# Transformer block on one core: batches 0 and 1 and their first score units taken first in the per-engine order, with small moves of q/k work

### Which function is being tuned?

```python
B, S, C, H = 8, 128, 256, 16; D = 16; HID = 4 * C
ada = (silu(cond) @ Wada.T + bada).reshape(B, 1, 6, C)
gamma1, gamma2, scale1, scale2, shift1, shift2 = [ada[:, :, i, :] for i in range(6)]
def attn(xin):
    q, k, v = split_heads(xin @ Wqkv.T + qkv_bias)              # 16 heads of 16
    qn = q / max(norm(q), 1e-12) * exp(min(scale_mul_log, log(100)))
    kn = k / max(norm(k), 1e-12)
    p = softmax(einsum('bhqd,bhkd->bhqk', qn, kn) + attn_bias)
    return einsum('bhqk,bhkd->bhqd', p, v) @ Wproj.T + bproj
x = x + attn(layernorm(x) * (scale1 + 1) + shift1) * gamma1
h = gelu_tanh((layernorm(x) * (scale2 + 1) + shift2) @ Wfc1.T + bfc1)
x = x + (h @ Wfc2.T + bfc2) * gamma2
```

### What does the change do?

The five lists are reordered: steps of batches 0 and 1, and what the first three units need, stand ahead of those of the later batches. QK_GROUPS gives batch 1 a group of its own, so that GpSimd need not have the sums of batch 2 to norm batch 1, and batches 6 and 7 become a pair. DUP_DVE = 0 moves the second copies of the low half of batch 0 from DVE to GpSimd, which made them for all other batches already. No computation changes; the number of fills stays.

```diff
-QK_GROUPS = ((0,), (1, 2), (3, 4), (5, 6), (7,))
+QK_GROUPS = ((0,), (1,), (2, 3), (4, 5), (6, 7))
-DUP_DVE = 1
+DUP_DVE = 0
 PLAN = {
     "PE": """
-        fill:0 ada:0 flip_x:0 fill:1 fill:2 vb:0 qk:0 flip_x:1 fill:3 fill:4 fill:5 fill:6 v:0 qk:1 flip_x:2
-        ada:1 ada:2 v:1 ada:3 fill:7 flip_x:3 qk:2 v:2 qk:3 flip_x:4 ada:4 qk:4 scores:0 scores:1 v:3 fill:8
-        fill:9 fill:10 fill:11 scores:2 scores:3 flip_x:5 values:0 qk:5 values:1 v:4 scores:4 scores:5 values:2
+        ada:0 flip_x:0 fill:0 qk:0 flip_x:1 fill:1 fill:2 qk:1 v:0 vb:0 ada:1 ada:2 fill:3 fill:4 fill:5
+        flip_x:2 ada:3 fill:6 fill:7 v:1 qk:2 scores:0 scores:1 ada:4 flip_x:3 fill:8 scores:2 fill:9 fill:10
+        v:2 qk:3 v:3 values:0 scores:3 flip_x:4 scores:4 values:1 qk:4 fill:11 scores:5 flip_x:5 values:2 qk:5
...
     "ACT": """
-        modulate1:0 modulate1:1 square:0 read_v:0 modulate1:2 square:1 read_v:1 modulate1:3 hi_k:0 hi_q:0
-        read_v:2 square:2 modulate1:4 square:3 exp:0 p_hi:0 exp:1 p_hi:1 read_v:3 hi_q:1 hi_k:1 hi_k:2 hi_q:2
-        modulate1:5 square:4 exp:2 exp:3 p_hi:2 p_hi:3 square:5 exp:4 p_hi:4 exp:5 p_hi:5 read_v:4 hi_k:3 hi_q:3
+        modulate1:0 square:0 modulate1:1 hi_q:0 hi_k:0 square:1 read_v:0 modulate1:2 read_v:1 hi_q:1 hi_k:1
+        exp:0 p_hi:0 exp:1 p_hi:1 square:2 modulate1:3 exp:2 p_hi:2 read_v:2 read_v:3 square:3 modulate1:4 exp:3
+        p_hi:3 exp:4 p_hi:4 square:4 modulate1:5 exp:5 p_hi:5 hi_q:2 hi_k:2 hi_k:3 square:5 hi_q:3 read_v:4
...
     "DVE": """
-        stats1:0 silu:0 norm1:0 stats1:1 ada:0 bias:0 stats1:2 norm1:1 vb:0 stats1:3 stats1:4 read_qk:0 norm1:2
-        norm1:3 sums:0 norm1:4 norm1:5 norm1:6 read_qk:1 norm1:7 qk_norm:0 sums:1 read_qk:2 lo:0 dup:0 sums:2
-        read_qk:3 ada:1 sums:3 max:0 max:1 read_qk:4 p_lo:0 p_lo:1 max:2 lo:1 max:3 sums:4 lo:2 o:0 p_lo:2
+        silu:0 stats1:0 norm1:0 ada:0 stats1:1 bias:0 stats1:2 norm1:1 stats1:3 read_qk:0 norm1:2 sums:0
+        qk_norm:0 read_qk:1 vb:0 lo:0 sums:1 stats1:4 norm1:3 norm1:4 norm1:5 max:0 max:1 lo:1 p_lo:0 read_qk:2
+        max:2 p_lo:1 ada:1 norm1:6 norm1:7 p_lo:2 sums:2 read_qk:3 max:3 sums:3 max:4 o:0 p_lo:3 read_qk:4 max:5
...
     "POOL": """
-        rstd1:0 rstd1:1 rstd1:2 rstd1:3 rstd1:4 v_parts:0 v_parts:1 v_parts:2 qk_norm:1 xg1:0 unit:1 xg1:1 xg1:2
-        unit:2 v_parts:3 dup:1 xg1:3 xg1:4 xg1:5 dup:2 xg1:6 qk_norm:2 xg1:7 unit:3 unit:4 v_parts:4 dup:3 dup:4
+        rstd1:0 rstd1:1 rstd1:2 rstd1:3 dup:0 qk_norm:1 unit:1 rstd1:4 v_parts:0 dup:1 v_parts:1 xg1:0 xg1:1
+        v_parts:2 xg1:2 v_parts:3 qk_norm:2 xg1:3 unit:2 unit:3 xg1:4 xg1:5 xg1:6 dup:2 dup:3 qk_norm:3 unit:4
...
     "SP": """
-        flip_q:0 flip_k:0 flip_p:0 flip_p:1 flip_q:1 flip_k:1 flip_q:2 flip_p:2 flip_p:3 flip_k:2 flip_p:4
+        flip_q:0 flip_k:0 flip_k:1 flip_p:0 flip_p:1 flip_q:1 flip_p:2 flip_p:3 flip_p:4 flip_p:5 flip_q:2
```

More of the change, by code:

```diff
@@ L89 @@
     "PE": """
-        fill:0 ada:0 flip_x:0 fill:1 fill:2 vb:0 qk:0 flip_x:1 fill:3 fill:4 fill:5 fill:6 v:0 qk:1 flip_x:2
-        ada:1 ada:2 v:1 ada:3 fill:7 flip_x:3 qk:2 v:2 qk:3 flip_x:4 ada:4 qk:4 scores:0 scores:1 v:3 fill:8
-        fill:9 fill:10 fill:11 scores:2 scores:3 flip_x:5 values:0 qk:5 values:1 v:4 scores:4 scores:5 values:2
-        values:3 scores:6 flip_x:6 scores:7 qk:6 scores:8 values:4 values:5 flip_o:0 scores:9 proj:0 v:5
-        scores:10 values:6 values:7 scores:11 flip_x1:0 values:8 flip_o:1 scores:12 flip_x:7 values:9 proj:1
@@ L95 @@
[L95 to L104, removed]
@@ L105 @@
-        flip_h2:5 values:27 fc2:32 fc2:33 fc1:40 fc1:41 fc2:34 fc2:35 flip_o:6 fc1:42 values:28 values:29 fc1:43
+        ada:0 flip_x:0 fill:0 qk:0 flip_x:1 fill:1 fill:2 qk:1 v:0 vb:0 ada:1 ada:2 fill:3 fill:4 fill:5
+        flip_x:2 ada:3 fill:6 fill:7 v:1 qk:2 scores:0 scores:1 ada:4 flip_x:3 fill:8 scores:2 fill:9 fill:10
+        v:2 qk:3 v:3 values:0 scores:3 flip_x:4 scores:4 values:1 qk:4 fill:11 scores:5 flip_x:5 values:2 qk:5
+        values:3 scores:6 scores:7 v:4 values:4 values:5 flip_x:6 qk:6 flip_o:0 scores:8 proj:0 scores:9
@@ new lines @@
+        values:6 v:5 values:7 scores:10 flip_x:7 scores:11 flip_x1:0 qk:7 values:8 flip_o:1 values:9 scores:12
+        scores:13 flip_h2:0 proj:1 v:6 values:10 values:11 fc1:0 scores:14 fc1:1 flip_x1:1 fc1:2 fc1:3 scores:15
+        fc1:4 values:12 fc1:5 flip_o:2 scores:16 fc1:6 v:7 values:13 fc1:7 scores:17 values:14 proj:2 scores:18
+        values:15 fc2:0 fc2:1 fc2:2 flip_h2:1 fc2:3 values:16 fc1:8 scores:19 flip_x1:2 fc1:9 fc1:10 scores:20
+        fc1:11 fc1:12 fc2:4 fc1:13 flip_o:3 fc1:14 values:17 fc2:5 fc2:6 fc2:7 fc1:15 flip_h2:2 proj:3 fc2:8
@@ new lines @@
+        scores:21 scores:22 flip_x1:3 values:18 values:19 fc1:16 fc1:17 fc2:9 fc1:18 fc2:10 fc2:11 fc1:19 fc1:20
+        fc2:12 values:20 fc1:21 flip_h2:3 fc1:22 scores:23 scores:24 fc1:23 fc1:24 values:21 flip_o:4 fc1:25
+        fc1:26 fc2:13 fc2:14 fc2:15 values:22 fc1:27 proj:4 fc2:16 scores:25 scores:26 fc2:17 flip_x1:4 fc1:28
+        fc1:29 fc2:18 fc2:19 fc1:30 fc2:20 fc1:31 scores:27 fc2:21 flip_h2:4 values:23 fc2:22 fc2:23 fc1:32
+        fc1:33 values:24 fc2:24 fc2:25 flip_o:5 fc1:34 scores:28 scores:29 fc1:35 proj:5 values:25 fc2:26 fc2:27
@@ L106 @@
+        fc2:28 fc2:29 flip_x1:5 fc1:36 fc1:37 values:26 fc2:30 fc2:31 fc1:38 fc1:39 scores:30 scores:31
+        flip_h2:5 values:27 fc2:32 fc2:33 fc1:40 fc1:41 fc2:34 flip_o:6 fc1:42 fc2:35 values:28 values:29 fc1:43
         proj:6 fc2:36 fc2:37 flip_x1:6 fc1:44 fc2:38 fc1:45 fc2:39 fc1:46 fc1:47 values:30 fc2:40 values:31
@@ L108 @@
         fc1:50 flip_x1:7 fc1:51 fc1:52 fc2:50 fc2:51 fc2:52 fc1:53 fc1:54 flip_h2:7 fc1:55 fc2:53 fc2:54 fc1:56
-        fc2:55 fc1:57 fc1:58 fc2:56 fc1:59 fc1:60 fc2:57 fc1:61 fc1:62 fc2:58 fc2:59 fc1:63 fc2:60 fc2:61 fc2:62
+        fc1:57 fc2:55 fc1:58 fc1:59 fc2:56 fc1:60 fc1:61 fc2:57 fc1:62 fc1:63 fc2:58 fc2:59 fc2:60 fc2:61 fc2:62
         fc2:63""",
     "ACT": """
-        modulate1:0 modulate1:1 square:0 read_v:0 modulate1:2 square:1 read_v:1 modulate1:3 hi_k:0 hi_q:0
-        read_v:2 square:2 modulate1:4 square:3 exp:0 p_hi:0 exp:1 p_hi:1 read_v:3 hi_q:1 hi_k:1 hi_k:2 hi_q:2
@@ L124 @@
-        exp:30 u:40 u:41 p_hi:30 tanh:9 read_o:6 u:42 exp:31 u:43 p_hi:31 read_x1:6 u:44 tanh:10 u:45 u:46 u:47
+        modulate1:0 square:0 modulate1:1 hi_q:0 hi_k:0 square:1 read_v:0 modulate1:2 read_v:1 hi_q:1 hi_k:1
+        exp:0 p_hi:0 exp:1 p_hi:1 square:2 modulate1:3 exp:2 p_hi:2 read_v:2 read_v:3 square:3 modulate1:4 exp:3
+        p_hi:3 exp:4 p_hi:4 square:4 modulate1:5 exp:5 p_hi:5 hi_q:2 hi_k:2 hi_k:3 square:5 hi_q:3 read_v:4
+        exp:6 modulate1:6 p_hi:6 exp:7 p_hi:7 read_o:0 square:6 exp:8 hi_k:4 p_hi:8 hi_q:4 exp:9 read_v:5 p_hi:9
@@ new lines @@
+        hi_k:5 modulate1:7 hi_q:5 exp:10 read_x1:0 p_hi:10 exp:11 p_hi:11 read_o:1 square:7 modulate2:0 exp:12
+        p_hi:12 exp:13 read_v:6 u:0 p_hi:13 u:1 exp:14 u:2 p_hi:14 u:3 read_x1:1 u:4 exp:15 read_o:2 u:5 p_hi:15
+        tanh:0 hi_k:6 exp:16 u:6 p_hi:16 u:7 hi_q:6 exp:17 hi_q:7 p_hi:17 read_v:7 exp:18 modulate2:1 p_hi:18
+        hi_k:7 u:8 tanh:1 read_x1:2 u:9 u:10 exp:19 u:11 p_hi:19 u:12 exp:20 read_o:3 u:13 u:14 p_hi:20 tanh:2
+        u:15 modulate2:2 read_x1:3 tanh:3 u:16 exp:21 u:17 p_hi:21 u:18 exp:22 u:19 p_hi:22 u:20 u:21
@@ L125 @@
+        modulate2:3 u:22 tanh:4 u:23 u:24 exp:23 read_o:4 exp:24 u:25 u:26 p_hi:23 p_hi:24 u:27 tanh:5 read_x1:4
+        exp:25 u:28 p_hi:25 u:29 u:30 exp:26 u:31 tanh:6 modulate2:4 exp:27 u:32 p_hi:26 p_hi:27 u:33 read_o:5
+        u:34 tanh:7 u:35 exp:28 p_hi:28 exp:29 read_x1:5 p_hi:29 u:36 u:37 tanh:8 u:38 u:39 modulate2:5 exp:30
+        u:40 u:41 p_hi:30 read_o:6 u:42 tanh:9 exp:31 u:43 p_hi:31 read_x1:6 u:44 tanh:10 u:45 u:46 u:47
         modulate2:6 tanh:11 read_o:7 gelu:48 gelu:49 gelu:50 read_x1:7 gelu:51 gelu:52 gelu:53 gelu:54
@@ L127 @@
     "DVE": """
-        stats1:0 silu:0 norm1:0 stats1:1 ada:0 bias:0 stats1:2 norm1:1 vb:0 stats1:3 stats1:4 read_qk:0 norm1:2
-        norm1:3 sums:0 norm1:4 norm1:5 norm1:6 read_qk:1 norm1:7 qk_norm:0 sums:1 read_qk:2 lo:0 dup:0 sums:2
-        read_qk:3 ada:1 sums:3 max:0 max:1 read_qk:4 p_lo:0 p_lo:1 max:2 lo:1 max:3 sums:4 lo:2 o:0 p_lo:2
-        p_lo:3 read_qk:5 max:4 max:5 sums:5 p_lo:4 o:1 p_lo:5 o_div:0 max:6 max:7 lo:3 lo:4 p_lo:6 read_qk:6
-        max:8 p_lo:7 o:2 sums:6 max:9 p_lo:8 x1:0 max:10 p_lo:9 o:3 o_div:1 max:11 p_lo:10 stats2:0 max:12 o:4
@@ L133 @@
[L133 to L137, removed]
@@ L138 @@
-        p_lo:26 u_in:7 p_lo:27 o_div:5 hid:7 max:28 max:29 o:12 x1:5 u_in:8 p_lo:28 stats2:5 p_lo:29 out:3
+        silu:0 stats1:0 norm1:0 ada:0 stats1:1 bias:0 stats1:2 norm1:1 stats1:3 read_qk:0 norm1:2 sums:0
+        qk_norm:0 read_qk:1 vb:0 lo:0 sums:1 stats1:4 norm1:3 norm1:4 norm1:5 max:0 max:1 lo:1 p_lo:0 read_qk:2
+        max:2 p_lo:1 ada:1 norm1:6 norm1:7 p_lo:2 sums:2 read_qk:3 max:3 sums:3 max:4 o:0 p_lo:3 read_qk:4 max:5
```

(26 more changed lines are left out.)

### Where does the old version spend its time?

How to read it: one execution, slowest core, us unless ns; L and a number is a source line. 1 busy time by engine, 2 the same in 40 slices (tenths; PEclk the granted TensorE clock), 3 DMA queues, 4 the chain that set the end, 5 groups by cost and what they waited for, 6 DMA issues and landing times.

```text
span 165.2 us, 3941 instructions
## 1 busy us (share of the span) xinstructions
PE 148.0 (90%) x1223; PEld 114.6 (69%) x1223; DVE 132.1 (80%) x504; ACT 115.0 (70%) x328; POOL 76.1 (46%) x138
## 2 busy tenths in 40 slices
PE   7969996998649987899879899999999999999991
PEld 2725854554324464648768789888999999999991
DVE  2259999779988699999999999999999999722101
ACT  3014345199688768999998988998789796544540
POOL 3115545889788428945986315343304405311000
PEclk9999999999995699999999999999999999999999
DMA  4999921506999399679749755399854616100001
GB/s 140 302 376 426 421 93 24 103 6 126 175 190 145 62 190 188 133 64 192 134 64 169 151 36 127 63 107 187 119 95 78 124 39 127 36 19 13 8 30 32
DMA packets 54900, 21.12 MB, mean 128 GB/s; under 512 B 51040, under 2 KB 53472, under 8 KB 54368
## 3 DMA queue, kind: packets, MB, share of 16 engines
q1 hardware_dynamic: 54880, 20.88, 60.1%
HBM read 7.24 MB, written 1.05 MB: 50 GB/s over the span
## 4 chain that ended last, share of the span: by engine, by line
PE 51%; DVE 29%; DMA 7%; ACT 5%; issue 3%; SPq 3%; POOL 0%; DVEq 0%; ACTq 0%
PE ps_f L921 17%; PE ps_f1a L906 8%; PE ps_f1b L906 8%; DVE ps_u L690 5%; DMA xn<-x_tok_dram 5%; PE ps_qk L828 4%; PE ps_misc L777 3%; DVE p L696 3%; PE ps_f1a L880 3%; PE ps_u L848 3%; DMA pT<-p 2%; DVE qk L649 2%; DVE ss L654 2%; DVE nmax L690 2%; PE ps_f1b L774 2%
## 5 line engine op out<-in xcount | busy, mean ns | idle before, releaser
L516 ACT ACTIVATE ps_u<-ps_u,nmax 128x128 f32<-128x128 f32 x128 | 36.0, 360 | 6.7 <-DVE nmax L690 6.3
L921 PE MATMUL ps_f<-hidT,wfc 128*128 128x128 f32 x256 | 34.9, 279 | 0.1
L690 DVE CUSTOM_DVE_ANT_0 ps_u<-ps_u,sm 128x128 f32<-128x128 f32 x128 | 33.0, 319 | 0.6 <-PE ps_u L848 0.5
L921 PEld LDWEIGHTS ps_f<-hidT,wfc 128*128 128x128 f32 x256 | 31.2, 192 | 0.8 <-issue 0.2
L696 DVE TENSOR_TENSOR p<-ps_u,p 128x512 f16<-128x512 f32 x32 | 21.7, 680 | 1.3 <-ACT p L523 1.3
L464 POOL TENSOR_TENSOR u_sq<-u 128x512 f32<-128x512 f32 x12 | 12.7, 1060 | 20.5 <-ACT u L552 20.5
L906 PE MATMUL ps_f1a<-h2T,wfc 128*128 128x128 f32 x128 | 20.4, 282 | 0.8 <-ACT u L552 0.6
L906 PE MATMUL ps_f1b<-h2T,wfc 128*128 128x128 f32 x128 | 20.2, 280 | 0.1
L523 ACT CAST p<-ps_u 128x512 f16<-128x512 f32 x32 | 19.6, 619 | 0.4
L828 PE MATMUL ps_qk<-wqkv,h1T 128*128 128x512 f32 x32 | 16.7, 648 | 2.9 <-ACT h1T L481 1.5
L774 PE MATMUL ps_f1b<-filler 128*128 128x512 bf16 x66 | 18.8, 403 | 0.0
(11 more groups left out here) (115 smaller groups left out, 300.6 us busy)
## 6 DMA issues: line engine op xcount, KB each, us to landing
wfc<-w_fc_dram SPq DMA_DIRECT2D x2, 1024.0 KB, 14.0
wada<-w_ada_dram SPq DMA_DIRECT2D x1, 1024.0 KB, 9.1
xT<-x_T_dram SPq DMA_DIRECT2D x1, 1024.0 KB, 11.2
out_dram<-outT SPq DMA_DIRECT2D x8, 128.0 KB, 2.3
wqkv<-w_qkv_dram SPq DMA_DIRECT2D x1, 768.0 KB, 6.3
xn<-x_tok_dram SPq DMA_DIRECT2D x3, 256.0 KB, 7.4
wada<-w_ada_dram SPq DMA_DIRECT2D x1, 512.0 KB, 3.9
pT<-p SPq DMA_TRANSPOSE x32, 3.3
```

Source lines behind the costliest of these rows:

```text
L516: last = nc.scalar.activation(sc, sc, ACT.Exp, scale=-1.0, bias=nmax[:, i % 2, h:h + 1])
L690: last = nc.vector.tensor_tensor_reduce(out=sc, in0=sc, in1=mask, scale=-1.0, scalar=F32_MAX, op0=ALU.add, op1=ALU.min, accum_out=nmax[:, ...
L921: last = nc.tensor.matmul(ps_f2[:, c * S:(c + 1) * S], wfc2[:, m, c * P:(c + 1) * P], hidT[:, b % 2, m], start=(m == 0 and c == 0), stop=( ...
```

### What were the times without the change?

| what | value |
|---|---|
| time, median of 3 runs | 166.37 us (166.23 to 166.62) |
| profiled execution: its time, its span | 167.0 us, 165.2 us |
| mean granted TensorE clock | 0.979 |
| PE busy | 148.0 us (90%) |
| DVE busy | 132.1 us (80%) |
| ACT busy | 115.0 us (70%) |
| POOL busy | 76.1 us (46%) |
| the chain that ended last | PE 51%, DVE 29%, DMA 7%, ACT 5% |

### What was predicted before the run?

DVE's order of work was taken to bound 11 to about 92 us, with PE and DVE full behind. Copies 1.2 us plus idle time 1.0 less new waits 0.6 gave 1.6: 166.37 - 1.6 = 164.8 us, between 163.0 and 166.9.

### Faster or slower?

The edit cost 0.68% of the run time.

The changed kernel takes 168.24 us (median of 20 runs, 166.39 to 171.77), the kernel before 166.84 us in 20 runs beside them. The ratio is 1.0068, with a 95% interval of 1.0038 to 1.0099: slower by 0.7%, outside the predicted range and on the other side of no change.

A forecast was written before the change was run, and what follows sets the result against it.

The forecast's parts named there:

- take off 0.6 us for new waits that a new order brings: No place named: waits caused by the new order, 0.6 us taken off the gain.
- hand most of its gain to the end: Behind 92 us, PE and DVE both full: a front that ends earlier should pass most of its gain on.
- The first scores: Batch 0: its q/k norm and first scores come about 2.3 us earlier.
- five small steps: Ahead of batch 0's q/k norm, 18.13 to about 20.4 us: three norm1, read_qk:1, one more norm1 taken away.
- The scores of batch 1: Batch 1: its separate norm should bring its scores several us forward.
- Those steps are only moved: DVE does the steps later, while the first units run; the earlier start is worth only the idle time closed.
- 1.0 us of closed idle time: Front, DVE: 1.0 us counted as gained out of 3.5 us of larger waits.
- the three waits that I had named: DVE in the front: 1.3 us for p_hi, 1.1 us for first values, 1.1 us for a q/k matmul can shrink.
- The copies moved to GpSimd: Batch 0, ahead of its transposes: two copies leave DVE, 1.2 us counted; about the same cost on GpSimd.
- the dip from 50 to 60 us: Granted clock 0.69 there: units without it give about 1 us more; a longer dip takes as much.
- The rival that I named: Front: GpSimd delays transposes and v_parts, PE's low clock lengthens; loses 1 us or more, 167.3 us; slower given 0.22.

The follow-up runs named there:

- The seventh: Changed kernel with units 19 to 24 put back to the order of before on all engines; 1.0122 (1.0064 to 1.0181) of the kernel before.
- one seam: Wait ahead of scores:26 in the changed kernel with units 19 to 24 put back on all engines; 1.0122 of the kernel before.
- one mix: New front; behind unit 18 TensorE's changed list with the other engines' lists of before; 1.0410 (1.0328 to 1.0491) of the kernel before.

### Why the kernel became slower and the forecast of a gain was wrong

The prediction was 164.8 us, a gain of 1.6 us: 1.2 us for two copies taken off DVE (VectorE), 1.0 us of DVE's idle time closed in the front, less 0.6 us for new waits. The changed kernel is 0.7% slower. Neither gain arrived, and the waits were three times as large.

- **Main cause.** The change did not only reorder the front. In the late part, where TensorE is full, it was more than an exchange of neighbours: it put values:18 and values:19, the products of the softmax weights with v in two units of four heads, four steps earlier in TensorE's list, and values:22 eleven steps earlier, ahead of fc1:27 (a piece of the MLP's first layer). TensorE then stands idle for the DMA transposes of p, 1.1 us ahead of values:19 and 0.5 us ahead of values:22, and from 92 to 120 us it is busy 26.07 us where it had been busy 27.83. Moving just these three steps back by three or four steps in the changed kernel brought it to 0.9996 of before (0.9956 to 1.0036). Moving the same three steps forward in the kernel before made one wait of 1.17 us, for values:19, and cost 0.8% (0.3 to 1.3%). With all lists behind unit 18 put back the changed kernel took 1.0022 of before; with only those lists changed, 1.0108. How the loss divides between values:18 and 19 and values:22 was not measured. That an idle microsecond is not made good there has a plain reading: from 120 to 145 us TensorE is busy 24.89 of 25 us in both kernels, so what starts later ends later.

- **The first step that failed: "take off 0.6 us for new waits that a new order brings".** I took the waits for a small toll on a gain in the front, and costed none of the moves in the late part, though the full diff has them and the profile showed that nothing is spare there. The measured toll was 1.1 + 0.5 us of waits on transposes, and 0.25 us more on p_lo: 1.8 us, not 0.6.

- **The second step that failed: "hand most of its gain to the end", 2.2 us of it.** With the late lists of before, the new front, copies and all, took 1.0022 of before (0.9991 to 1.0054), so it was worth nothing that could be measured, where 2.2 us would have been 0.987. The next three points say where it went.

- **The first scores: right way, too small.** I forecast them 2.3 us earlier, from taking five small steps out of the way of the q/k norm. They came 5.5 us earlier (31.79 to 26.33 us). The five steps were 2.1 us of it. By the traces I had left out two parts: the statistics of batches 6 and 7 stood ahead of the q/k read of batch 0 too, which starts 1.15 us earlier (14.91 to 13.76 us), and the sums and the norm itself take 0.8 and 1.2 us less (the norm 2.7 us for 3.9 us), because five of their DVE instructions took 0.18 to 0.19 us with GpSimd idle, where they had taken 0.53 to 0.66 us, each beside GpSimd's work on v. That GpSimd's work is what made them longer is read from the traces and was not tested. The modulation of batch 0 started 1.6 us earlier as well (9.8 to 8.2 us), but this was gone by the end of the q/k matmuls behind it (12.54 for 12.65 us): at a granted clock of 0.50 they took 3.44 us for 1.98 us. The scores of batch 1 came 6.5 us earlier (44.67 to 38.17 us), several us as I had said.

- **"Those steps are only moved": right, and more so than I priced it.** I still counted 1.0 us of closed idle time. From 11 to 60 us DVE was busy 42.78 us before and 42.53 us after: no idle time was closed. Of the three waits that I had named, those for the first values and for a q/k matmul went (1.1 us each), the one for p_hi grew from 1.3 to 2.3 us, and those for scores grew from 0.5 to 4.0 us, 2.57 us of it for the first scores. The lead of 5.5 us was 1.9 us by the scores of unit 9 (59.4 to 57.5 us), as DVE did the postponed norms and sums between the units. Ahead of unit 19 TensorE waited another 1.4 to 1.7 us for the transpose that values:15 reads, in the traces of all seven kernels with the new front and in none of the four with the old one; in six of those seven the granted clock was 0.57 to 0.79 from 84 to 92 us, and 1.00 in all four. The seventh, at 1.00 there, had a lead of 1.2 us at the scores of unit 18 and of 0.1 us at those of unit 19, against the same late lists behind the old front. So this wait can take the rest of the lead without a lower clock; no run took the wait away to test it.

- **The copies moved to GpSimd: right on size, wrong on worth.** DVE's busy time fell by 1.2 us. GpSimd did the copies in 0.40 us each, and they didn't delay the front. But the 1.2 us showed up nowhere in the time.

- **The stretch of low clock.** I wrote that units without the dip from 50 to 60 us would give about 1 us more. The dip left that place (0.69 to 1.00 in the changed kernel), but 84 to 92 us, at 1.00 before, was at 0.57, and the mean over the profiled execution was 0.966 for 0.979. What that cost was not measured.

- **The rival that I named** was a front that loses 1 us because of GpSimd and low clock, at 167.3 us. That the time moved its way is chance: the front lost nothing that could be measured. Low clock as the main cause is ruled out by two traces with low clock at nearly the same places (at 63 and at 87 us for 3.4 us each): with the changed late lists the span was 168.0 us, with the old ones 165.1 us.

### What carries over to other kernels?

Read a reordering of static lists from its end backwards: where the engine that sets the end is full, check each step that moved forward against the moment when its input lands, here 3.0 to 4.8 us after the transpose is issued. Take the time of that very transfer from the trace, not the usual one: the transpose for values:19 took 4.3 us in the kernel before already, against a median of 3.3 us. A front that starts its first unit earlier by postponing other work of the same engine wins only the idle time that it closes. Treat the lists of all engines as one schedule: putting one engine's stretch back, or cutting all lists at a unit where their contents differ, made waits of its own (1.8 us at one seam, 4% in one mix), so an undo experiment needs a single move or a cut where the orders agree.

### What did the runs show of the hardware?

The transposes of p, all of one size, took 3.0 to 4.8 us from issue to landing in the changed kernel. Of the two issued from 96 to 104 us one took 3.2 us and the other 4.8 us, and the one that values:19 waits for was the slow one: issued at 97.05 us, waited for until 101.87 us. A margin worked out from the usual 3.2 us would have been 1.6 us short. The one that values:22 waits for took 4.71 us. Why these two were slow is not shown.

Small DVE instructions were longer beside GpSimd's work on v: five in the sums and the q/k norm of batch 0 took 0.53 to 0.66 us in the kernel before, each while such a GpSimd instruction ran, and 0.18 to 0.19 us in the changed kernel, where GpSimd was idle.

Execution times of one kernel spread more than the mean granted clock explains: two runs of the changed kernel at 0.990 took 168.37 and 166.39 us, and one at 0.968 took 166.66 us.
